# Variance of the gated rows on VectorE, seeds ahead of the turned exponentials, and products of ones ahead of the final stage

## The edit

`variance_x2` reads `bn_stats` and `bn_aggr` of VectorE in every step; the centring products and `squared_x2` are gone. On ScalarE `seeds(k)` stands directly behind `exponentials(k - 1)`, and `offset_x3` behind `turned_p`. TensorE issues 48 products of ones ahead of the final loop and 12, 6 and 5 behind the scores of its first three steps, into a PSUM bank that is free then.

```diff
+FINAL_BRIDGE = 48
+STEP_BRIDGE = (12, 6, 5)
...
-            def squared_x2(g):
-                act.wait_ge(s_x2c, g + 1)
-                for t in range(PER):
-                    last = act.activation(square2_g[:, t, :], bank[0][:, GC + t * P:GC + (t + 1) * P],
-                                          ACT.Square, scale=float(D) ** -0.5, accum_out=squares2[:, g % 2, t:t + 1])
-                last.then_inc(s_square2, 1)
...
                 turned_x2(k)
-                squared_x2(k)
                 if k > 2:
                     turned_x3(k - 3)
                 if k > 0:
                     exponentials(k - 1)
+                if k < SEEDED:
+                    seeds(k)
+                if k > 0:
+                    turned_p(k - 1)
                 if k > 2:
                     offset_x3(k - 3)
-                if k > 0:
-                    turned_p(k - 1)
-                if k < SEEDED:
-                    seeds(k)
...
                 pe.wait_ge(s_x2T_ev, g + 1)
-                if g < LAST:
-                    for t in range(PER):
-                        last = pe.matmul(bank[0][:, GC + t * P:GC + (t + 1) * P], x2T_g[:, t * P:(t + 1) * P], centre,
-                                         start=True, stop=True)
-                    last.then_inc(s_x2c, 1)
...
+            def keep_busy(n):
+                for i in range(n):
+                    pe.matmul(bank[3][:, :].rearrange("p (a b) -> p a b", b=P), ones16[:],
+                              ones16[:].unsqueeze(1).to_broadcast([P, 4, P]), start=True, stop=True)
+
             pe.wait_ge(s_aT_ev, 1)
             pe.wait_ge(s_masked, 2)
+            pe.wait_ge(s_gelu, HC * EXPERTS)
+            keep_busy(FINAL_BRIDGE)
             for k in range(LAST):
                 scores(k)
+                if k < len(STEP_BRIDGE):
+                    keep_busy(STEP_BRIDGE[k])
...
             def variance_x2(g):
-                if g == LAST:
-                    return v.tensor_scalar(ve3[:, g, 0, :], mv3[:, 2, :, 1], EPS, None, ALU.add)
-                v.wait_ge(s_square2, g + 1)
-                return v.tensor_scalar(ve3[:, g, 0, :], squares2[:, g % 2, :], EPS, None, ALU.add)
+                return v.tensor_scalar(ve3[:, g, 0, :], mv3[:, 2, :, 1], EPS, None, ALU.add)
...
                     peak(k - 1)
+                sums_x2(k)
                 if k > 2:
                     sums_x3(k - 3)
-                    v.drain()
+                v.drain()
+                moments(2)
+                if k > 2:
                     moments((k - 3) % 2)
```

More of the change, by code:

```diff
@@ L267, in build @@
         squares = sb("squares", [P, 2, PER])
-        squares2 = sb("squares2", [P, 2, PER])
-        square2_g = sb("square2_g", [P, PER, D])
         near3 = sb("near3", [P, SEEDED, 3, PER])
@@ L400, in build @@
         s_half3 = sem("s_half3")
-        s_x2c = sem("s_x2c")
-        s_square2 = sem("s_square2")
         s_x2 = sem("s_x2")
@@ L1160, in scores @@
                     pe.wait_ge(s_x2T_ev, g)
-                    pe.wait_ge(s_square2, g)
                 for t in range(PER):
```

## The computation

```python
x = x + _L0_xattn_ref(_layernorm(x, axis=-1), ...)
x = x + _L0_ffn_ref(_layernorm(x, axis=-1), ...)       # top 2 of 8 experts, gated
x = x + _L1_xattn_ref(_layernorm(x, axis=-1), ctx_1024, ctx_1024, mask_Bx1xS2_ik1, ...)
x = x + _L1_ffn_ref(_layernorm(x, axis=-1), ...)       # a weighted sum of adapters: one 128x128 product

def _layernorm(x, axis=-1, eps=1e-05):
    m = jnp.mean(x, axis=axis, keepdims=True)
    v = jnp.var(x, axis=axis, keepdims=True)
    return (x - m) / jnp.sqrt(v + eps)
```

## The kernel as it stood

| | |
|---|---|
| time, median of 3 | 225.07 us (223.81 to 225.35) |
| profiled execution | 226.54 us, its span 224.7 us |
| TensorE busy | 184.9 us (82%) |
| VectorE busy | 140.6 us (63%) |
| ScalarE busy | 119.7 us (53%) |
| GpSimd busy | 120.1 us (53%) |

### One profiled run, no edit

One profiled execution on the slowest core, in us unless ns is written; L12 is line 12 of the kernel. 1 busy time (PEld: TensorE's weight loads), 2 busy tenths in 40 slices (PEclk: granted clock), 3 DMA queues, 4 the chain that ended last, 5 costly groups with the idle time before them and its releaser, 6 DMA issues.

```text
span 224.7 us, 4217 instructions
## 1 busy us (share of the span) xinstructions
PE 184.9 (82%) x1161; PEld 145.9 (65%) x1161; DVE 140.6 (63%) x606; ACT 119.7 (53%) x353; POOL 120.1 (53%) x134
## 2 busy tenths in 40 slices
PE   7888899998887878897999999980178798897970
PEld 2577799997886766757667866770156566565740
DVE  4776788899877894366465442260244478788771
ACT  2468889876445695442543454342044666665720
POOL 5223025445566467778778777403777777504330
PEclk9999999999999999999999999999555799999996
DMA  6949993100000001122322232211112122200011
GB/s 224 276 103 288 323 307 149 26 23 26 25 23 28 26 0 50 47 64 65 96 73 60 66 105 82 60 35 58 53 52 54 51 54 55 72 23 23 28 46 47
DMA packets 19769, 18.36 MB, mean 82 GB/s; under 512 B 2544, under 2 KB 16166, under 8 KB 19622
## 3 DMA queue, kind: packets, MB, share of 16 engines
q1 hardware_dynamic: 17370, 13.40, 19.7%
q0 software_dynamic: 2368, 4.73, 7.9%
q10 hardware_dynamic: 12, 0.00, 0.0%
HBM read 13.93 MB, written 4.19 MB: 81 GB/s over the span
## 4 chain that ended last, share of the span: by engine, by line
PE 48%; POOL 13%; issue 11%; DVE 10%; ACT 9%; DMA 4%; DVEq 3%; SPq 0%; POOLq 0%; ACTq 0%
PE bank L1127 11%; PE bank L1115 9%; POOL xr_g L576 5%; PE bank L886 3%; POOL y_all L597 3%; ACT p_g L830 2%; POOL h_g L566 2%; PE bank L990 2%; PE bank L1223 2%; PE bank L1175 2%; PE bank L1206 2%; PE bank L934 2%; POOL xh_g L558 1%; DMA xr_g<-expert_rows_in,row_of 1%; PE bank L1169 1%
## 5 line engine op out<-in xcount | busy, mean ns | idle before, releaser
L576 POOL DMA_INDIRECT xr_g<-expert_rows_in,row_of x32 | 37.7, 1177 | 12.2 <-issue 9.1
L597 POOL DMA_INDIRECT y_all<-expert_rows_out,from_slot x32 | 30.4, 951 | 20.6 <-DMA expert_rows_out<-y_g 11.2
L767 ACT ACTIVATE h_g<-bank,cols 128x512 f32<-128x512 f32 x32 | 21.7, 688 | 28.7 <-PE bank L1115 28.0
L1127 PE MATMUL bank<-w_all,h_g 128*128 (+1 forms) x256 | 30.1, 275 | 0.0
L1127 PEld LDWEIGHTS bank<-w_all,h_g 128*128 128x128 f32 x256 | 29.5, 192 | 0.5 <-issue 0.5
L1115 PE MATMUL bank<-xrT_g,w_g 128*128 128x512 f32 x56 | 25.2, 592 | 0.0
L552 POOL TENSOR_TENSOR rstd<-ve,cst 128x2 f32<-128x2 f32 x8 | 5.7, 714 | 27.3 <-DVE ve L1407 27.3
L1115 PEld LDWEIGHTS bank<-xrT_g,w_g 128*128 128x128 f32 x56 | 10.1, 190 | 10.0 <-issue 9.8
L1598 DVE SCALAR_TENSOR_TENSOR x_all<-y_all,gate,x_all 128x128 f32<-128x128 f32 x32 | 10.1, 348 | 10.0 <-DMA y_all<-expert_rows_out,from_slot 9.3
L1487 DVE COPY w_g<-w_all 128x512 f32<-128x512 f32 x8 | 3.5, 434 | 19.6 <-PE bank L1115 14.0
L604 POOL TENSOR_TENSOR rstd<-ve,cst 128x2 f32<-128x2 f32 (+2 forms) x7 | 6.2, 885 | 17.4 <-DVE ve L1650 8.7
(11 more groups left out here) (268 smaller groups left out, 522.7 us busy)
## 6 DMA issues: line engine op xcount, KB each, us to landing
w_all<-in_L_ffn_w SPq DMA_DIRECT2D x1, 2048.0 KB, 10.4
expert_rows_out<-y_g SPq DMA_DIRECT2D x8, 256.0 KB, 2.4
mask_i<-in_mask_Bx1xS_ik SPq DMA_DIRECT2D x1, 1024.0 KB, 7.2
expert_rows_in<-xh_g SPq DMA_DIRECT2D x8, 128.0 KB, 1.8
out<-fin_g SPq DMA_DIRECT2D x8, 128.0 KB, 1.8
ctx_all<-in_ctx SPq DMA_DIRECT2D x1, 768.0 KB, 7.6
cst<-in_constants SPq DMA_DIRECT2D x1, 640.0 KB, 4.0
x_all<-in_x SPq DMA_DIRECT2D x2, 256.0 KB, 3.5
```

Source lines behind the costliest of these rows:

```text
L576: pool.indirect_dma_start(out=xr_g[:, e % 2, c, :], out_offset=None, in_=xbuf, in_offset=bass.IndirectOffsetOnAxis(ap=row_of[:, e * SC + c ...
L597: pool.indirect_dma_start(out=y_all[:, t, k, :], out_offset=None, in_=ybuf, in_offset=bass.IndirectOffsetOnAxis(ap=from_slot[:, k, t:t + 1 ...
L767: act.activation(h_g[:, c, :], bank[1 + c][:, :], ACT.Gelu, bias=cols36[:, bass.ds(HC * e + c, 1)]).then_inc(s_gelu, 1)
L1127: last = pe.matmul(bank[6][:, s * D:(s + 1) * D], h_g[:, c, s * P:(s + 1) * P], w2_all[:, bass.ds(e, 1), c, :].rearrange("p a d -> p (a d) ...
```

## Timing with the edit

Run time went down by 0.82%.

The changed kernel takes 222.89 us (median of 9 runs, 222.03 to 223.41) against 225.27 us of the kernel before (9 runs, 223.28 to 226.44): ratio 0.9918, 95% interval 0.9889 to 0.9948. The ratio is not the quotient of the two medians, which would be 0.9894; where the size of the gain matters, both are given.

A forecast was written before the change was run, and what follows sets the result against it. The last stage was taken as bound by gathers of gated rows, half-clock TensorE early and a nearly full VectorE loop from the fourth step. Early gain 3.0 less 0.9 later gave 2.1 us: likeliest 222.8 us, 8 in 10 between 220.6 and 225.0.

The forecast's parts named there:

- The clock was to be held by the ones: Early steps of the last stage: products of ones should hold TensorE's clock, granted at 0.50 from 168 us; no separate size.
- Groups 2 and 3 were to be held by their gathers: Early steps: group 2 goes on near 171.7 us; gathers keep group 3 from being complete before about 176.3 us.
- Early gain 3.0 us: Early steps: group 3's second half begins near 177.0 us instead of 180.01; 3.0 us gained, the rest held by gathers.
- The later steps were to lose 0.9 us: Fourth to seventh steps: VectorE takes 0.48 + 0.25 us more a step, with 0.41 us idle before; 0.9 us net lost.
- The tail was to stay as it was: End of the last stage, after group 7's rows: as before, no gain or loss.
- the 2.1 us forecast: Whole last stage: 3.0 - 0.9 = 2.1 us gained, perhaps a little more where TensorE gets slack.
- the class held likelier, over 1%: Whole kernel: faster by over 1%, chance 0.48, against within 1% 0.43 and slower by over 1% 0.09.

## Afterwards

### Why the prediction held, and which of its steps did not

The forecast was 222.8 us and the kernel takes 222.89 us. The main cause of the gain is the order on ScalarE: with the seeds directly behind the exponentials they no longer stand in the queue behind the turned exponentials, which wait for TensorE. With the old order put back alone the changed kernel took 224.95 us, 2.06 us more, and the whole gain was gone; in the traces the last stage, from the issue of the first gather of gated rows to the end, grew by 1.33 us. With the variance left on TensorE and ScalarE the same order shortened the stage by 1.40 us (67.25 to 65.85), so it does not need the variance to move. Both pairs had the products of ones; the order without the ones and without the moved variance was not run. Without the ones, but with the other two parts, the kernel took 223.67 us, by its ratio (0.9984) not clearly less than before, though its trace has the early gain in full.

The parts add up along one line of traces, one for each kernel, each the length of that stage. The kernel before, in a run near its median: 68.08 us. With the products of ones: 67.25. With the order as well: 65.85. With the variance on VectorE as well, which is the changed kernel: 66.85. The variance is a cost of 1.00 us in that sum: 1.62 us in the fourth to seventh steps of the loop, less 0.64 us in the tail behind it, and 0.02 us ahead of them.

Step by step:

- The clock was to be held by the ones, and was: 1.00 in the stretch from 168 us, where the trace before showed 0.50 and the kernel without the ones shows 0.50 from 168 to 170 us. But the prediction gave the clock a share of the gain without pricing it. Without the ones group 3's second half of gated rows (the fourth of eight groups) still began as early as with them, 21.82 us after the first gather.
- Groups 2 and 3 were to be held by their gathers. They are: VectorE's last wait ahead of them is the gather, 0.67 and 0.62 us.
- Early gain 3.0 us: this is the step that was mis-sized. Where group 3's second half would begin was right: 22.1 us after the first gather by the forecast, 21.82 measured. Where it began before was read from one trace of the kernel before, a run of 226.54 us in which the granted clock was 0.50 up to 176 us, and the gain was then taken off the median of 225.07 us. Against that trace group 3's second half did move by 3.27 us, counted from the first gather. In a second trace, of a run of 224.69 us, the clock was back in the window of 170 to 172 us, and against it the gain is 23.37 - 21.82 = 1.55 us. The page of the Trainium skill titled "TensorE: Matmul & The Clock Gate", under "What's actually happening", says that the moment at which the clock rises differs from run to run of one kernel, and puts the cost of the rise under 1% of a usual span. On the first the traces agree (between 170 and 172 us in one, after 176 us in the other). The second they do not test: 1.70 us between the stages of the two runs, 0.8% of 222.9, is the difference of two rises and not the cost of one.
- The later steps were to lose 0.9 us to the statistics on VectorE: 0.2 gained, then 0.25, 0.25 and 0.6 lost. Against the second trace the fourth step went from 6.04 to 5.72, the fifth from 6.05 to 6.71, the sixth from 6.40 to 6.24 and the seventh from 4.81 to 5.31 us: 0.68 us lost in all. The total was near and the mechanism right in the main: making those statistics twice cost 1.80 us of time and left the first three steps alone. The split was not: the sixth step gained 0.16 us where a loss was forecast, as 0.51 us of idle time of VectorE ahead of its scaled scores fell to 0.15 us.
- The tail was to stay as it was and became 0.36 us shorter (21.41 to 21.05 us from group 7's rows to the end). By the next scaled scores 0.06 us of this is there, where a wait of 0.16 us of VectorE for ScalarE's squares of group 5 is gone. Another 0.32 us comes at the last group's two aggregations, which no longer have 0.21 us of idle time between them; no wait explains that gap.

So the sum in the traces of the two kernels, both of runs within 0.5 us of their medians, is 1.55 - 0.68 + 0.36 = 1.23 us in the stage, less than the 2.1 us forecast. These two runs lie 1.43 us apart (224.69 and 223.26 us): the 1.23 us, and 0.17 us by which the first gather came earlier. The medians are 2.38 us apart, and the ratio stands for 1.85 us (0.0082 x 225.27); what usual runs gain beyond the traced pair is open. That the forecast of 222.8 us was met to 0.1 us is luck in part: the early gain was read from an unusual run and taken off a usual time, and the stage gave about 0.6 of the 2.1 us. By the ratio the gain is 0.8%, within 1% (forecast with 0.43) and not in the class held likelier, over 1% (0.48).

### What to carry to other kernels

In an engine's queue, put a short producer that another engine waits for ahead of an instruction that itself waits for a third engine; here the order was worth 1.33 us of the stage on top of the ones and the variance, and 1.40 us on top of the ones. Before work is moved to relieve one engine, look which engine is the loop in that stage: two `bn_stats` and two aggregations a step cost 1.62 us in four steps in which VectorE had been busy for 6.2 to 6.8 of 8 us, and 1.00 us in all, as the tail became shorter. A gain that is read from one trace should be read from a run near the median, above all where the clock changes within the stage.

### What the runs showed of the hardware

- Two runs of the kernel before (226.54 and 224.69 us), with the first gather issued 0.1 us apart, had the granted clock back at least 4 us apart: 0.90 in the window of 170 to 172 us in one, 0.50 up to 176 us in the other. The stage differed by 1.70 us, all of it ahead of group 3's second half (25.09 against 23.37 us); the four steps behind it agree to 0.01 us.
- In the kernels with the variance on TensorE and ScalarE, VectorE idled for 0.51 us ahead of the scaled scores of the sixth step in every trace (194.09 us in the first one of before), though no wait ended there and other steps show 0.15 us; with the variance on VectorE that gap is 0.15 us, and the fifth step's four aggregations take 0.62 instead of 0.38 us together, in all but the kernel with the statistics made twice. Their cause is open.
